# Matmuls of a two-stage cross attention issued as four 32-column tiles

**Trace summary.** One profiled execution on the slowest core, in us unless ns is written; L12 is line 12 of the kernel. 1 busy time (PEld: TensorE's weight loads), 2 busy tenths in 40 slices (PEclk: granted clock), 3 DMA queues, 4 the chain that ended last, 5 costly groups with the idle time before them and its releaser, 6 DMA issues.

```text
span 87.4 us, 1978 instructions; the slowest of 8 cores (85.9 to 87.4 us)
## 1 busy us (share of the span) xinstructions
PE 81.1 (93%) x741; PEld 53.3 (61%) x741; DVE 53.9 (62%) x111; ACT 53.5 (61%) x118; POOL 18.4 (21%) x34
## 2 busy tenths in 40 slices
PE   6998999999999999779999999999999799999940
PEld 2357867699677885455668554664444465777630
DVE  0005799776759979999998608869896900102070
ACT  0601257877713643657968968967669968977300
POOL 7162972361930134029100000000000000000000
PEclk9999999999999999999999999999999999999999
DMA  0789789622226667503715400000000000000002
GB/s 5 123 210 223 199 210 210 223 68 67 87 68 170 146 157 198 128 24 95 152 47 167 157 6 0 0 0 7 0 0 0 0 0 7 0 0 0 7 0 78
DMA packets 5551, 7.08 MB, mean 81 GB/s; under 512 B 978, under 2 KB 4422, under 8 KB 5542
## 3 DMA queue, kind: packets, MB, share of 16 engines
q1 hardware_dynamic: 5062, 6.68, 30.0%
q10 hardware_dynamic: 480, 0.28, 1.7%
HBM read 3.86 MB, written 0.74 MB: 53 GB/s over the span
## 4 chain that ended last, share of the span: by engine, by line
PE 82%; DVE 8%; ACT 5%; issue 2%; DVEq 0%; ACTq 0%
PE U L400 23%; PE sx L400 21%; PE ring L400 18%; PE M L400 17%; DVE mx L1012 4%; ACT pr L777 3%; DVE cm L1030 1%; DVE o L1079 1%; PE sx L403 1%; ACT pc L777 1%; PE U L403 1%; ACT q L777 0%; PE M L403 0%; DVE rec L1071 0%; ACT c2T L777 0%
## 5 line engine op out<-in xcount | busy, mean ns | idle before, releaser
L1012 DVE TENSOR_REDUCE mx<-sx 128x1 f32<-128x800 f32 (+1 forms) x32 | 30.2, 984 | 2.9 <-PE sx L400 2.6
L777 ACT ACTIVATE pr<-ring 128x512 f32<-128x512 f32 (+1 forms) x46 | 25.7, 596 | 5.8 <-PE ring L400 5.0
L400 PE MATMUL ring<-qa,ka 122*128 122x256 bf16 (+1 forms) x92 | 15.9, 275 | 0.6 <-ACT pr L777 0.3
L400 PE MATMUL sx<-ka,qa 122*128 122x400 bf16 (+1 forms) x64 | 14.8, 334 | 0.2
L400 PE MATMUL U<-pr,v 128*32 128x256 f32 (+3 forms) x208 | 14.9, 359 | 0.0
L400 PEld LDWEIGHTS ring<-qa,ka 122*128 122x128 bf16 (+1 forms) x92 | 7.3, 99 | 8.6 <-ACT pr L777 5.0
L400 PEld LDWEIGHTS U<-pr,v 128*32 128x32 f32 (+1 forms) x208 | 5.8, 108 | 4.5 <-issue 3.4
L400 PEld LDWEIGHTS sx<-ka,qa 122*128 122x128 bf16 x64 | 5.6, 99 | 3.9 <-DVE mx L1012 1.4
L1122 POOL TENSOR_TENSOR kp<-kr,kp 128x400 bf16<-128x400 f32 x4 | 3.8, 942 | 6.3 <-ACT kp L777 6.3
L777 ACT ACTIVATE pc<-M,cm 128x256 f32<-128x256 f32 x6 | 2.8, 470 | 3.7 <-DVE cm L1030 3.7
L400 PE MATMUL M<-const-bfloat16-1.0 128*128 128x512 bf16 (+1 forms) x11 | 4.9, 487 | 0.0
(11 more groups left out here) (154 smaller groups left out, 132.7 us busy)
## 6 DMA issues: line engine op xcount, KB each, us to landing
ka<-kp SPq DMA_DIRECT2D x6, 250.0 KB
ka<-kp SPq DMA_DIRECT2D x12, 62.5 KB
ka<-kscr SPq DMA_DIRECT2D x6, 125.0 KB
lt<-late SPq DMA_DIRECT2D x1, 502.0 KB, 5.6
cT<-ctx_t SPq DMA_DIRECT2D x2, 150.0 KB, 4.4
kscr<-kpr SPq DMA_DIRECT2D x4, 75.0 KB
wca<-wcaw SPq DMA_DIRECT2D x1, 288.0 KB, 4.9
hT<-x_t SPq DMA_DIRECT2D x1, 256.0 KB, 4.7
```

Source lines behind the costliest of these rows:

```text
L400: return nc.tensor.matmul(o, lhs, rhs, start=start, stop=stop)
L777: return nc.scalar.activation(o, i, func, **kw)
L1012: nc.vector.tensor_reduce(mx[:, p, half, 2 * t + h % 2:2 * t + h % 2 + 1], both, AX.XY, ALU.max)\
```

**Starting point.**

| | before |
|---|---|
| measured, median of 3 (lowest, highest) | 90.34 us (89.84, 91.35) |
| the profiled execution's own time | 89.2 us |
| its span on the slowest core | 87.4 us (85.9 to 87.4 over the cores) |
| granted TensorE clock, mean | 0.998 to 1.0 of full speed |
| TensorE matmul busy | 81.1 us (93%), 741 matmul records |
| TensorE weight load busy | 53.3 us (61%), overlapping the matmuls |
| VectorE busy | 53.9 us (62%) |
| ScalarE busy | 53.5 us (61%) |
| chain that ended last | PE 82%, DVE 8%, ACT 5%, issue 2% |

**Computes.**

```python
def _L0_xattn_ref(...):            # 20 heads of 8, 16 + 16 tokens of the context as keys
    z = gate_a * attend(q, k_anat, v_anat) + gate_d * attend(q, k_dis, v_dis)
    return z @ w_out.T + b_out + x                     # x: (8, 256, 160)

def _L1_xattn_ref(x, ctx, ...):    # ctx: (8, 1601, 96)
    enc, ca = ctx[:, :1597], ctx[:, 1597:]             # 1597 keys, 4 extra tokens
    hs = _mha(x @ Wq, enc @ Wk, enc @ Wv)              # 8 heads of 20, 256 queries
    ca_q1 = einsum('btc,th->bch', ca, Wq_ca)[:, indices, :]   # 96 rows, repeated to 256
    ca_hs1 = _mha(ca_q1, x, x)
    ca_hs2 = _mha(ca_hs1 @ Wq, ca @ Wk_ca, ca @ Wv_ca)
    return (hs + ca_hs2) @ Wout + b_out + x
```

**Change tried.** A helper `mm4` cuts a matmul by its output partitions into pieces of 32, each with 32 columns of the stationary operand, all with the same moving operand. The scores, the maximum's scores, the placing of the queries, the context scores, the second context projection, the repeat, the product `vw`, the collecting of the sums, the join and the last projection use it. Transposes, the projections of layer 0, the keys and values, and `ca_scores2` (96 output partitions) stay as they were. The last value tile, of 61 keys, is now padded with zeros to 128, the column of ones too, so `values` always contracts over 128 rows; what the probabilities hold in rows 61 to 127 of that tile is finite and is multiplied by zero. GpSimd does two more memsets for this. The order of the steps is another one: `values` and `scores` alternate more finely, and in the late pairs more of `values` comes earlier.

```diff
--- before.py
+++ after.py
@@ -78,24 +78,24 @@
 
 
 ORDER = """
-kb tokens busy:2 queries0:0 gz gate_exp gl max0:0 scores0:0 sub0:0 max0:1 sub0:1 token_values sum0:0 exp0:0
-exp0:1 invert0:0 sum0:1 queries0:1 busy:3 ring:k:0 ring:k:1 scores0:1 second_part:0 turn0:0:0 gate turn0:0:1
...
+values:0:2 max:18 values:0:3 scores:1:0 scores:1:1 max:19 values:0:4 scores:1:2 values:0:5 scores:1:3 ca_weigh2
+max:20 scores:1:4 ca_repeat scores:1:5 max:21 values:0:6 scores:1:6 max:22 scores:1:7 collect:0 max:23
+scores:1:8 values:1:0 scores:1:9 values:1:1 scores:1:10 max:24 scores:1:11 max:25 max_rows:2 values:1:2
+scores:1:12 max:26 scores:2:0 values:1:3 scores:2:1 max:27 scores:2:2 values:1:4 scores:2:3 max:28 scores:2:4
+max:29 scores:2:5 values:1:5 scores:2:6 max:30 scores:2:7 values:1:6 max:31 scores:2:8 scores:2:9 values:2:0
+values:2:1 collect:1 scores:2:10 scores:2:11 values:2:2 max_rows:3 values:2:3 scores:2:12 values:2:4 scores:3:0
+scores:3:1 scores:3:2 values:2:5 values:2:6 scores:3:3 scores:3:4 scores:3:5 scores:3:6 collect:2 values:3:0
+values:3:1 turn_z scores:3:7 scores:3:8 scores:3:9 scores:3:10 join scores:3:11 values:3:2 scores:3:12
 values:3:3 values:3:4 last:0 last:1 project:0 project:1
 """
 
...
@@ -399,6 +399,13 @@
             def mm(o, lhs, rhs, start=True, stop=True):
                 return nc.tensor.matmul(o, lhs, rhs, start=start, stop=stop)
 
+            def mm4(o, lhs, rhs, start=True, stop=True):
+
+                for c in range(0, o.shape[0], PAD):
+                    e = min(c + PAD, o.shape[0])
+                    last = mm(o[c:e], lhs[:, c:e], rhs, start, stop)
+                return last
+
             def transpose(o, i):
                 return nc.tensor.transpose(o, i, ident)
 
@@ -454,7 +461,7 @@
                     pe.wait_ge(kv2_ready, 1)
                     pe.wait_ge(late_loaded, 16)
                     for g in range(G):
-                        last = mm(bank[:, 0:D], v2b[:, g, :],
+                        last = mm4(bank[:, 0:D], v2b[:, g, :],
                                   lt[:, OL["wo1"]][:, g * D:(g + 1) * D], g == 0, g == G - 1)
                 last.then_inc(ring_full, 1)
 
@@ -537,7 +544,7 @@
                 for at, h in enumerate(heads):
                     g, j = divmod(h, HG)
                     for a in range(3):
-                        last = mm(bank[0:KR, off + at * n:off + (at + 1) * n], sel[:, a, j, :], qp[:, a, g, cols], a == 0, a == 2)
+                        last = mm4(bank[0:KR, off + at * n:off + (at + 1) * n], sel[:, a, j, :], qp[:, a, g, cols], a == 0, a == 2)
                 last.then_inc(sel_full, 1)
 
             def max_scores(n):
@@ -565,8 +572,8 @@
 
                     pe.wait_ge(sx_read, n - 1)
                 a, b, w = HALF[half]
-                mm(sx[1 - n % 2][:, 0:w], qa[:, h, qt[t]], ka[:, h, a:a + w])
-                mm(sx[1 - n % 2][:, 512:512 + w], qa[:, h, qt[t]], ka[:, h, b:b + w]).then_inc(sx_full, 1)
+                mm4(sx[1 - n % 2][:, 0:w], qa[:, h, qt[t]], ka[:, h, a:a + w])
+                mm4(sx[1 - n % 2][:, 512:512 + w], qa[:, h, qt[t]], ka[:, h, b:b + w]).then_inc(sx_full, 1)
 
             def max_rows(p):
 
@@ -594,7 +601,7 @@
                     pe.wait_ge(exp_done, n - 3)
                 rows = P if t < KT - 1 else LAST
                 for i in range(HP):
-                    last = mm(score_bank(n)[0:rows, i * S:(i + 1) * S], ka[:, HP * p + i, t * P:t * P + rows],
+                    last = mm4(score_bank(n)[0:rows, i * S:(i + 1) * S], ka[:, HP * p + i, t * P:t * P + rows],
                               qa[:, HP * p + i, :])
                 last.then_inc(st_full, 1)
 
@@ -613,22 +620,20 @@
                 for q in range(QT if p == FIRST else 1):
                     bank, cols = (last_bank(q), qt[q]) if p == FIRST else (U[:, 0:S], slice(0, S))
                     for t in tiles:
-                        rows = P if t < KT - 1 else LAST
                         for j in range(HP):
                             at = (HP * j + t % 2) * PAD
-                            last = mm(bank[at:at + PAD, :], v[0:rows, t, HP * p + j, :],
-                                      pr[0:rows, (p * KT + t) % NP, j * S + cols.start:j * S + cols.stop], t < 2, t >= KT - 2)
+                            last = mm(bank[at:at + PAD, :], v[:, t, HP * p + j, :],
+                                      pr[:, (p * KT + t) % NP, j * S + cols.start:j * S + cols.stop], t < 2, t >= KT - 2)
                 last.then_inc(pv_done, 1)
 
             def last_values(q):
 
                 for t in range(2 * WHOLE, KT):
                     pe.wait_ge(exp_done, FIRST * KT + t + 1)
-                    rows = P if t < KT - 1 else LAST
                     for j in range(HP):
                         at = (HP * j + t % 2) * PAD
-                        last = mm(last_bank(q)[at:at + PAD, :], v[0:rows, t, HP * FIRST + j, :],
-                                  pr[0:rows, (FIRST * KT + t) % NP, j * S + q * P:j * S + (q + 1) * P], False, t >= KT - 2)
+                        last = mm(last_bank(q)[at:at + PAD, :], v[:, t, HP * FIRST + j, :],
+                                  pr[:, (FIRST * KT + t) % NP, j * S + q * P:j * S + (q + 1) * P], False, t >= KT - 2)
                 last.then_inc(last_done, 1)
 
             def turn_h():
@@ -648,7 +653,7 @@
                 pe.wait_ge(*m_free("ca_scores", n))
                 for u in range(2):
                     g, m = divmod(2 * n + u, CT // G)
-                    last = mm(M[:, u * S:(u + 1) * S],
+                    last = mm4(M[:, u * S:(u + 1) * S],
                               caqb[:, g].rearrange("p h c -> p (h c)")[:, m * P:(m + 1) * P], hT[:, g, :])
                 last.then_inc(cs_full, 1)
 
@@ -682,7 +687,7 @@
                 pe.wait_ge(*m_free("ca_second"))
                 for g in range(G):
                     for a in range(G):
-                        last = mm(M[:, g * NC2:(g + 1) * NC2], wq[:, a, g, :], c1T[:, a, :], a == 0, a == G - 1)
+                        last = mm4(M[:, g * NC2:(g + 1) * NC2], wq[:, a, g, :], c1T[:, a, :], a == 0, a == G - 1)
                 last.then_inc(c2_full, 1)
 
             def ca_scores2():
@@ -698,7 +703,7 @@
                 pe.wait_ge(p2_ready, 1)
                 pe.wait_ge(*m_free("ca_repeat"))
                 pe.wait_ge(p2_padded, 1)
-                mm(M[:, 0:S], p2w[:, :], wca[0:NC2, OCA["repeat"]])\
+                mm4(M[:, 0:S], p2w[:, :], wca[0:NC2, OCA["repeat"]])\
                     .then_inc(pe_full, 1)
 
             def collect(p):
@@ -707,7 +712,7 @@
                 pe.wait_ge(late_loaded, 16)
                 pe.wait_ge(*m_free("collect", p))
                 for t in range(QT):
-                    last = mm(M[:, t * 64:t * 64 + HP * (D1 + 1)], us[:, p % 2, qt[t]], lt[:, OL["pick"]])
+                    last = mm4(M[:, t * 64:t * 64 + HP * (D1 + 1)], us[:, p % 2, qt[t]], lt[:, OL["pick"]])
                 last.then_inc(proj_full, 1)
 
             def turn_z():
@@ -725,8 +730,8 @@
                 pe.wait_ge(zt_read, 1)
                 pe.wait_ge(*m_free("join"))
                 for t in range(QT):
-                    mm(M[:, t * D:(t + 1) * D], p2e[:, qt[t]], vw[:, :], True, False)
-                    last = mm(M[:, t * D:(t + 1) * D], znT[:, qt[t]], lt[0:FIRST * HP * D1, OL["wo3"]], False, True)
+                    mm4(M[:, t * D:(t + 1) * D], p2e[:, qt[t]], vw[:, :], True, False)
+                    last = mm4(M[:, t * D:(t + 1) * D], znT[:, qt[t]], lt[0:FIRST * HP * D1, OL["wo3"]], False, True)
                 last.then_inc(zp_full, 1)
 
             def project(t):
@@ -735,7 +740,7 @@
                 pe.wait_ge(sx_read, PAIRS * SLOTS)
                 wop = lt[:, OL["wop"]]
                 for a, b in ((0, HP + D), (HP + D, HP * WO)):
-                    mm(project_bank(t, a > 0)[:, 0:b - a], us[:, FIRST % 2, qt[t]], wop[:, a:b]).then_inc(proj_full, 1)
+                    mm4(project_bank(t, a > 0)[:, 0:b - a], us[:, FIRST % 2, qt[t]], wop[:, a:b]).then_inc(proj_full, 1)
 
             def fill(n):
 
@@ -778,7 +783,7 @@
 
             def value_tiles(bank, i):
                 if i == 0:
-                    act.wait_ge(v_padded, 2)
+                    act.wait_ge(v_padded, 4)
                 t0, t1 = 3 * i, min(3 * i + 3, KT)
                 rows = P if t1 < KT else LAST
                 f(v[0:rows, t0:t1, :, 0:D1],
@@ -1158,7 +1163,10 @@
                 last.then_inc(caqb_ready, 1)
 
             nc.gpsimd.memset(v[:, :, :, D1 + 1:PAD], 0.0).then_inc(v_padded, 1)
-            nc.gpsimd.memset(v[:, :, :, D1:D1 + 1], 1.0).then_inc(v_padded, 1)
+            nc.gpsimd.memset(v[:, 0:KT - 1, :, D1:D1 + 1], 1.0).then_inc(v_padded, 1)
+            nc.gpsimd.memset(v[:, KT - 1, :, 0:D1 + 1], 0.0).then_inc(v_padded, 1)
+            pool.wait_ge(v_padded, 3)
+            nc.gpsimd.memset(v[0:LAST, KT - 1, :, D1:D1 + 1], 1.0).then_inc(v_padded, 1)
             third_part(0)
             third_part(1)
```

(20 more changed lines are left out.)

**Outcome.** New time over old: 0.929, so faster.

The changed kernel takes 83.50 us (82.95 to 83.87) against 90.09 us (89.23 to 91.35) for the kernel before, a ratio of 0.929 with a 95% interval of 0.920 to 0.939: 6.6 us, or 7%, faster. Every ratio here compares fast executions alone, since the kernel before and three of the experiments had executions up to some 12% slower (99.84 us against a median of 89.20 in one of them), and the medians can hold such slow executions (in the two later sets, with the experiments, the kernel before had medians of 89.93 and 89.39 us). The forecast of 87.8 us with a range of 85.2 to 90.4 had the direction and missed the size.

What follows compares the result with a forecast made beforehand. TensorE was taken to bound the kernel where the change acts; 1.3, 0.6 and 1.7 us make 3.6 us, less 0.5 and 0.6 leaves 2.5 us of gain. It predicted 87.8 us, between 85.2 and 90.4.

Steps and rivals of the forecast that it cites:

- the array empties in that time: At tile-shape changes around values: the array empties, 0.14 us on entering and 0.11 on leaving, 0.25 per round trip.
- TensorE bounds the stretch: From 54 to 62 us TensorE is busy all 8.00 us; time taken away shortens the end until ScalarE or VectorE take over.
- tiles side by side stream no faster: Matmuls cut into tiles: side-by-side tiles stream no faster than one full-width matmul.
- 17 blocks of `values`-like products before and 12 after: Blocks in the step order: about 17 in the old and 12 in the new, so 5 x 0.25 = 1.3 us go.
- a guessed 0.6 us for the last key tile: Last key tile, 61 columns and 61 rows, a shape of its own: padding and tiles of 32 give perhaps 0.6 us more.
- 1.7 us to float32 products: Float32 products, such as 96-column ones going from 0.25 to 0.165 us: some 25 at 0.07 us give 1.7 us.
- 0.5 us off for the issue of 720 more weight-load and matmul pairs: About 720 more matmul and weight-load pairs, no margin at 27 ns each: 0.5 us taken off the gain.
- bfloat16 tiles might not stream side by side: Score matmuls: at 35 ns a pair, 104 grow by 32 ns, 3.3 us, ending near 91.5 us; slower by over 2% 0.12.
- 0.6 us for waits on ScalarE and VectorE: Waits on ScalarE and VectorE: another 0.6 us taken off the gain, leaving 2.5 us.

**Why the prediction was right in direction and short in size.**

The main cause: after the change almost all products on TensorE have one tile shape, 128 rows by 32 columns, and each change of shape that disappears gives back 0.11 us; 28 of them, about 3.1 us, went from the stretch in which TensorE sets the end, which became 6.0 us shorter. Inserting 20 one-column products of full width into the changed kernel took it from 83.5 to 88.0 us (in one execution, the end of TensorE's work from 77.4 to 81.9 us), while the same 20 cut into tiles of 32 gave 85.2 us. Cutting all these products into tiles of 64 columns instead, side by side but of another shape than the `values` product, gave 89.2 us, no faster than the kernel before (ratio 0.9985), with 51 changes of shape from the first transposed score product on where the changed kernel has 6. The runs show the price, 0.22 us for a change and back; that the array empties in that time is the forecast's reading of it and wasn't shown.

Point by point:

- The forecast said that TensorE bounds the stretch and that time taken from it shortens the end. Right: from the first transposed score product to the last product it took 43.9 us before and 37.9 after, and the time fell by 6.6 us.
- It said that tiles side by side stream no faster and that the gain is the emptying of the array at a change of shape, 0.25 us for a round trip. The first is right: two score products of 256 columns take 0.22 us as two full-width records and as eight in tiles, and in the kernel before the records of a full-width float32 product of 256 columns (`M` from `hT`) start 0.22 us apart, just like the groups of four records of `values`. The price of a round trip was near in size: the inserted products showed 0.22 us.
- It counted 17 blocks of `values`-like products before and 12 after, and gave 1.3 us for them, with a guessed 0.6 us for the last key tile: 1.9 us. This term failed. From the first transposed score product on, where TensorE sets the end, the changes of shape fell from 34 to 6, which is 17 round trips and 3, and 28 x 0.11 = 3.1 us. The forecast's 12 is what the whole new order has (24 changes), and its 17 what this stretch alone had before, so the two numbers don't count the same thing. Before that product the changes went up, from 10 to 18, and its start moved by only 0.2 us; what hid or paid for them wasn't separated. The last key tile alone is a good part: with its 61 rows not padded the changed kernel took 84.6 us, and the stretch 1.0 us longer.
- It gave 1.7 us to float32 products. About 1.1 us came in that stretch: the four products of the second context projection went from 0.88 to 0.66 us in the chain, the join from 1.33 to 1.09, a collecting step from 0.38 to about 0.15, three times. The direction held. The forecast counted some 25 products at 0.07 us; on the path 14 gained: 0.06 us each for the four of 96 columns, 0.12 each for the six of 42, and 0.24 for the four of the join together. At full width the records of both the 96 and the 42 columns start 0.11 us apart. A weight load of these products takes 0.19 us on average at full width and 0.11 in tiles of 32; whether the gain comes from that wasn't separated. The last projection, of 162 columns, gained next to nothing (busy 1.36 us before and 1.30 after).
- It took 0.5 us off for the issue of 720 more weight-load and matmul pairs and left open that bfloat16 tiles might not stream side by side. Neither showed on the median core: eight records of 256 columns in bfloat16 take the 0.22 us that two full-width ones took, 27 ns a record, and four inserted tiles of one column cost 0.02 to 0.03 us together. On the slowest core of the profiled execution TensorE had one pause of 0.7 us from start to start with no wait that the profile names, and core 4 a shorter one; the kernel before had none on any core. Whether the number of instructions brings it stays open.
- It took off 0.6 us for waits on ScalarE and VectorE. The sign was wrong, and this is the second half of the miss. By the starts of its records TensorE stood still for an exponential or a maximum for some 1.6 us of this stretch before and 0.5 us after: 1.1 us gained where 0.6 was to be lost. It is the order that brings it: with full-width products in the new order 0.4 us, with the tiles in the old order 2.5 us, much of it around 66 to 68.5 us, where seven score steps stand nearly in a row. The order by itself still gives no time: it took 89.7 us against 89.9 (ratio 1.0075, a little slower), since each extra alternation cost 0.22 us. The tiles with the old order gave 87.3 us. Only with one tile shape is alternation nearly free (behind each other a score group takes 0.22 us and one of `values` 0.43), and `values` can be put between `scores` while ScalarE clears a bank. From the first transposed score product to the last product the four combinations took 43.9 us (neither), 44.4 (order alone), 41.3 (tiles alone) and 37.9 (both).

The forecast had 2.5 us of gain in all. Of the measured 6.0 us of this stretch 3.1 go to the changes of shape, 1.1 to float32 products and 1.1 to waits; 0.7 us are left. Some of that is the price of a change, which next to `values` is 0.12 to 0.14 us and not 0.11; the rest wasn't placed. The 0.11 us, the role of the shape and the joint effect of tiles and order are shown by runs; the split is arithmetic on them and on the starts of the records.

**What to carry to other kernels.**

When small-tile products (32 output columns) alternate with full-width ones, look at the same group in the chain behind its own kind and behind the other: a fixed surcharge that vanishes inside a run of one shape (0.57 us against 0.43 here) is the price of the change, and cutting the full-width products into the same tiles removes it at no streaming cost (0.22 us for two score products in both forms), if rows and columns both agree, odd last tiles included (10 changes of the rows alone cost 1.0 us here). Count the changes of shape only where TensorE sets the end. Then search the order again: one tuned to avoid alternation leaves waits on the other engines that free alternation can fill (2.5 us of them with the tiles in the old order, 0.5 in the new), and here that was worth more (41.3 to 37.9 us) than the tiles under the old order (43.9 to 41.3).

**What the runs showed of the hardware that was not expected.**

- Four bfloat16 tiles of 32 columns and two of 64 stream side by side as fast as one full-width product: two score products of 256 columns take 0.22 us in all three forms, two maximum score products of 400 columns 0.34.
- A change of the rows alone (61 rows against 128, always 32 columns) costs about what a change of the columns does: 10 such changes made the stretch from the first transposed score product on 1.0 us longer.
- Four one-column bfloat16 products in four column tiles cost 0.02 to 0.03 us together. On core 0 of that kernel the first four start 2 to 4 ns apart.
- With one shape, products of different kinds stream at the same time in different column tiles: in the lines below `values` and scores start 0.01 us apart. Here that gained little, as most groups fill all four tiles.
- Twice the TensorE instructions (741 against 1445 matmul records, 0.18 MB of instruction fetches against 0.10) left no gap on six of the eight cores. On core 4 TensorE started nothing for 0.4 us at 50 us, and on core 5, the slowest, for 0.7 us, of which the chain has 0.35:

```profile
50.84 0.35 issue
51.20 0.41 PE L400 MATMUL U<-pr,v 128*32 128x256 f32 x3 [0.35 <-issue]
51.21 0.50 PE L400 MATMUL ring<-qa,ka 122*32 122x256 bf16 x3
```

The kernel with the one-column probe in tiles (1525 records) has four more such pauses on three cores, of 0.5 to 1.4 us from start to start. Each of the six ended 2.5 to 3.0 us after an instruction fetch of its core had begun; that the fetch is the cause isn't shown.
